# A decoder layer: query spread by blocks, a reordered start, and self-attention scores tiled by rows

**Trace summary.** The page is one execution under the profiler, slowest core; times in us unless marked ns, Lnnn a source line. Parts: engine busy times, 40 slices in busy tenths (PEclk is TensorE's granted clock), DMA queues, the critical chain, the costliest instruction groups (busy, mean ns, idle before and its releaser), DMA issues.

```text
span 679.6 us, 12918 instructions
## 1 busy us (share of the span) xinstructions
PE 591.6 (87%) x3856; PEld 306.8 (45%) x3856; DVE 442.2 (65%) x717; ACT 303.8 (45%) x641; POOL 424.9 (63%) x394
## 2 busy tenths in 40 slices
PE   4863988699999999998999999999999899986965
PEld 4331644353544554464456354455446444433322
DVE  2711796378776887489658867588758966745451
ACT  1330144335644374346534564337444744563450
POOL 5002027558965886598776896488659877789300
PEclk9895889799999999999989999999999999997896
DMA  8567630353116510481018311661048101100000
GB/s 310 211 210 245 236 119 18 78 210 166 43 29 228 211 44 1 115 323 57 17 42 271 154 43 31 225 215 43 1 130 333 32 15 47 43 9 1 22 1 14
DMA packets 31410, 77.22 MB, mean 114 GB/s; under 512 B 11378, under 2 KB 25042, under 8 KB 28915
## 3 DMA queue, kind: packets, MB, share of 16 engines
q1 hardware_dynamic: 31186, 75.36, 33.1%
q10 hardware_dynamic: 160, 1.05, 0.4%
HBM read 58.66 MB, written 2.88 MB: 91 GB/s over the span
## 4 chain that ended last, share of the span: by engine, by line
PE 62%; DVE 12%; issue 7%; POOL 6%; ACT 5%; SPq 3%; DMA 3%; POOLq 0%; ACTq 0%; DVEq 0%
PE st_ps L649 11%; PE mx_ps L677 10%; PE pv_ps L664 9%; POOL acc L1096 5%; PE mi_ps L459 4%; PE mi_ps L466 4%; PE mi_ps L453 4%; PE mi_ps L512 4%; SPq L371 3%; PE mi_ps L631 2%; DVE mx_p L1020 2%; DVE sm L982 2%; PE mi_ps L537 2%; DMA b_eff<-acc 2%; PE mi_ps L635 2%
## 5 line engine op out<-in xcount | busy, mean ns | idle before, releaser
L1096 POOL TENSOR_TENSOR acc<-acc,p_ring 125x448 f32<-125x448 f32 x300 | 359.8, 1199 | 49.2 <-ACT p_ring L833 23.5
L1020 DVE TENSOR_REDUCE mx_p<-mx_ps 128x1 f32<-128x500 f32 x336 | 210.7, 669 | 101.7 <-PE mx_ps L677 100.6
L833 ACT ACTIVATE p_ring<-st_ps 125x448 f32<-125x448 f32 x384 | 189.7, 544 | 171.4 <-PE st_ps L649 164.4
L649 PE MATMUL st_ps<-q_st,c_st 98*125 98x448 f32 x384 | 155.3, 432 | 13.4 <-ACT p_ring L833 7.7
L677 PE MATMUL mx_ps<-c_st,q_st 96*128 96x500 f32 x336 | 139.4, 446 | 14.9 <-DMA q_st<-q_hl 11.2
L649 PEld LDWEIGHTS st_ps<-q_st,c_st 98*125 98x125 f32 x384 | 68.7, 191 | 117.1 <-ACT p_ring L833 88.2
L1104 POOL TENSOR_TENSOR rstd<-mv,eps_col 128x1 f32<-128x1 f32 x24 | 4.6, 192 | 153.2 <-DVE mv L894 153.2
L664 PE MATMUL pv_ps<-p_ring,c_nat 125*32 125x448 f32 x768 | 94.4, 564 | 1.0 <-ACT p_ring L833 0.9
L677 PEld LDWEIGHTS mx_ps<-c_st,q_st 96*128 96x128 f32 x336 | 63.2, 196 | 41.4 <-issue 20.6
L1096 POOL TENSOR_TENSOR acc<-p_ring 125x448 f32<-125x448 f32 x30 | 36.6, 1221 | 27.3 <-ACT p_ring L833 27.3
L466 PE MATMUL mi_ps<-ctx_sb,wkv_sb 128*32 128x375 f32 x512 | 48.1, 496 | 0.7 <-DVE p L943 0.7
(11 more groups left out here) (111 smaller groups left out, 671.0 us busy)
## 6 DMA issues: line engine op xcount, KB each, us to landing
ctx_sb<-in_ctx_t SPq DMA_DIRECT2D x16, 3000.0 KB, 11.1
c_st<-ct_hl SPq DMA_DIRECT2D x192, 46.9 KB, 2.0
q_st<-q_hl SPq DMA_DIRECT2D x96, 56.0 KB, 2.0
x_sb<-in_x SPq DMA_DIRECT2D x16, 112.0 KB
out_y<-x3n SPq DMA_DIRECT2D x16, 112.0 KB
wq_sb<-in_wq SPq DMA_DIRECT2D x2, 512.0 KB, 4.4
ctx_sb<-in_lora_a SPq DMA_DIRECT2D x1, 1024.0 KB, 6.8
ctx_sb<-in_lora_b SPq DMA_DIRECT2D x1, 1024.0 KB, 8.7
```

Source lines behind the costliest of these rows:

```text
L649: mm(st_ps[unit % STB][0:KC, 0:HALF], c_st[:, b % 4, t * KT + k * KC:t * KT + (k + 1) * KC], q_st[:, b // 2 % 2, b % 2, half * HALF:(half ...
L833: act.activation(p_ring[:, unit % PR, :], st_ps[unit % STB][0:KC, 0:HALF], ACT.Exp, scale=float(L) ** -0.5).then_inc(exp_done, 1)
L1020: ve.tensor_reduce(mx_p[:, p:p + 1], mx_ps[unit % MXB][:, 0:KP], AX.X, ALU.max).then_inc(red_done, 1)
L1096: po.tensor_tensor(dst, first, p_ring[:, unit % PR, :].rearrange("p (h s) -> p h s", s=S), ALU.add).then_inc(acc_done, 1)
```

**Old kernel.**

| what | value |
|---|---|
| median time | 679.4 us |
| the profiled execution: time / span | 681.57 us / 679.6 us |
| TensorE (PE) busy | 591.6 us, 87% |
| VectorE (DVE) busy | 442.2 us, 65% |
| GpSimd (POOL) busy | 424.9 us, 63% |
| ScalarE (ACT) busy | 303.8 us, 45% |
| mean granted TensorE clock | 0.947 |
| in the start: memset of `x_sb` ahead of the first load | 0.91 us |
| in the start: gap of ScalarE's first copy (at 8.63 us, chain) | 1.28 us |
| in the start: first transposes of pair 0 begin | 7.45 us |

**Computes.**

```python
x = x + attn(layernorm(x))                 # causal, 32 query heads of 16, 8 key heads
x = x + cross(layernorm(x), ctx)           # 16 heads
x = x + ffn(layernorm(x))                  # LoRA factors mixed by a gate per pair

# attn:  q = x @ wq; k = x @ wk; v = x @ wv
#        softmax(q k^T / 4, causal) v, then @ wo
# cross: C_kv = ctx @ Wkv_d                               (1500 x 32)
#        q = ((x @ Wq_d) @ W_qk) as 16 heads of 32
#        softmax(q C_kv^T / sqrt(32)) (C_kv @ Wv_u)
# ffn:   A_eff[p] = sum_n gate[p, n] lora_A[n]; B_eff[p] likewise
#        x @ kernel + bias + (x @ A_eff) @ B_eff + (x @ A_s) @ B_s
```

**Patch.**

- `spread_q` is split into four blocks of heads, each with a semaphore of its own. In the loop blocks 0 and 1 are issued after `H` and blocks 2 and 3 after the maxima's transpose `MT` of the second sequence; a row maximum waits for its own block. For pair 0 the sync queue and ScalarE's queue issue half of the spreads each, and the wait for the LoRA factors in DRAM (`eff_out`) stands later.
- The loads of the start are reordered: `x` comes padded to 64 rows in one DMA without a memset before it, the context of sequence 0 ahead of the LoRA tables, the context of sequence 1 early, since the LoRA tables have other buffers. The eight LoRA products are put between the steps from the softmax to the cross query. TensorE does eight matmuls on `ident` first, and ScalarE an exponential on one column.
- The self-attention scores `S0` to `S3` become `SA` and `SB`. The upper and the lower 64 contracted rows are multiplied by themselves, each with the keys of 4 groups, into a bank each.
- `STEPS` and `PIECES_IN` are changed: where the maxima stand among the steps, `SN1` ahead of `AS`, `SB` ahead of the first softmax.

```diff
-IDENT_MADE, MASKS_MADE, PADS_MADE, ALL_MADE = 2, 6, 10, 12
-
-
-PIECES_IN = [3, 2, 4, 3, 0, 0, 0, 3, 4, 1, 3, 0]
+IDENT_MADE, MASKS_MADE, PADS_MADE, CST_MADE, ALL_MADE = 2, 6, 10, 11, 12
+
+
+Q_BLOCKS = {0: (0,), 1: (1,), 3: (2,), 5: (3,)}
+
+PIECES_IN = [3, 2, 4, 0, 0, 0, 0, 3, 4, 0, 3, 0]
 
 
...
     [("Ah", "a"), ("M", 2), ("L0", "n"), ("M", 1), ("A", "a"), ("AS", "a"), ("N0", "n")],
     [("CT", "a"), ("M", 1), ("T1", "n")],
     [("K", "n"), ("M", 1), ("Qh", "n"), ("M", 3), ("Q1", "n")],
-    [("M", 1), ("S0", "n"), ("S1", "n"), ("S2", "n"), ("S3", "n"), ("SM0", "n"), ("NM", "m"), ("SM1", "n")],
+    [("WA", "n"), ("M", 1), ("SA", "n"), ("M", 2), ("WB", "n"), ("M", 1), ("NM", "m"), ("SB", "n"), ("SM0", "n"),
+     ("SM1", "n")],
     [("SE0", "n"), ("Ah", "b"), ("MT", "m"), ("A", "b"), ("SE1", "n"), ("V", "n"), ("SN0", "n")],
-    [("CT", "b"), ("AS", "b"), ("SN1", "n")],
+    [("CT", "b"), ("SN1", "n"), ("AS", "b")],
     [("P0", "n"), ("M", 1), ("P1", "n"), ("M", 1), ("P2", "n"), ("P3", "n"), ("XC", "f"), ("M", 1)],
     [("O1", "n"), ("M", 3), ("Y", "f")],
     [("DN", "f"), ("Wh", "n"), ("M", 1), ("W1", "n"), ("M", 1), ("DT", "f"), ("N1", "n")],
-    [("YT", "f"), ("T2", "n"), ("M", 2), ("CQ", "n"), ("H", "n"), ("N2", "f")],
+    [("YT", "f"), ("M", 1), ("T2", "n"), ("M", 1), ("CQ", "n"), ("M", 1), ("H", "n"), ("N2", "f")],
     [("NM", "o"), ("T3", "f")],
     [("MT", "o"), ("F1", "f"), ("Fh", "f"), ("F2", "f")],
 ]
 
 BANK = {"Ah": (1, 0), "A": (1, 0), "CT": (1, 0), "MT": (0, 1), "T1": 1, "K": 1, "Qh": 0, "Q1": 0,
-        "S0": 1, "S1": 0, "S2": 1, "S3": 0, "V": 0, "P0": 1, "P1": 0, "P2": 1, "P3": 0, "O1": 0, "Y": 1,
+        "SA": (0, 1), "SB": (0, 1), "V": 0, "P0": 1, "P1": 0, "P2": 1, "P3": 0, "O1": 0, "Y": 1,
         "DN": 1, "Wh": 0, "W1": 0, "DT": 1, "YT": 1, "T2": 0, "CQ": 0, "H": 1, "T3": 0,
         "F1": 0, "Fh": 1, "F2": 1}
...
-        khat = sb("khat", [128, 2, G, S])
+        khat = sb("khat", [128, 2, G // 2, S])
         vhat = sb("vhat", [128, 2, G // 2, 2 * HD])
...
 
         pool_c = sem("pool_c", 0)
...
+            if n == 0 and name in ("Ah", "A"):
+                return mx_ps[MXB - 1]
             b = BANK[name]
             return mi_ps[b[n % 2] if isinstance(b, tuple) else b]
+
+        def spread_first_q(dma, part, dst, t):
+
+            dma(q_st[dst:dst + L, 0, :, t * 4 * S:(t + 1) * 4 * S].bitcast(F32),
+                q_hl[t * L:(t + 1) * L, part, :, :].bitcast(F32)).then_inc(q_in[0][t], 16)
 
         def lora_bank(q):
...
-            def spread_q(n):
-
-                for part, dst in ((0, 0), (0, L), (1, 2 * L)):
-                    if dst == 0:
-                        sp.wait_ge(qh_hi, due(qh_hi, n + 1))
-                    if part == 1:
-                        sp.wait_ge(qh_lo, due(qh_lo, n + 1))
-                    for t in range(4):
+            def spread_q(n, blocks):
+
+                sp.wait_ge(qh_hi, due(qh_hi, n + 1))
+                sp.wait_ge(qh_lo, due(qh_lo, n + 1))
+                for t in blocks:
+                    for part, dst in ((0, 0), (0, L), (1, 2 * L)):
                         dma(q_st[dst:dst + L, n % 2, :, t * 4 * S:(t + 1) * 4 * S].bitcast(F32),
-                            q_hl[t * L:(t + 1) * L, part, :, :].bitcast(F32)).then_inc(q_in[n % 2], 16)
+                            q_hl[t * L:(t + 1) * L, part, :, :].bitcast(F32)).then_inc(q_in[n % 2][t], 16)
 
             def spread_m(b):
...
-            sp.wait_ge(dve_c, due(dve_c, 1))
             load_x(0)
+            dma(wk_sb[:, :, :], wk.rearrange("(c p) n -> p c n", p=128)).then_inc(w_attn, 16)
             for c in range(2):
                 dma(wq_sb[:, 2 * c:2 * c + 2, :], wq[c * 256:(c + 1) * 256, :].rearrange("(c p) n -> p c n", p=128))\
                     .then_inc(w_attn, 16)
-            dma(wk_sb[:, :, :], wk.rearrange("(c p) n -> p c n", p=128)).then_inc(w_attn, 16)
             dma(wv_sb[:, :, :], wv.rearrange("(c p) n -> p c n", p=128)).then_inc(w_attn, 16)
             dma(wkv_sb[:, :, :], wkv_d.rearrange("(p c) n -> p c n", c=CH)).then_inc(w_latent, 16)
-            for k in range(2):
-                dma(lora_raw[k], (lora_a, lora_b)[k].rearrange("n (e f) r -> (n e) (f r)", e=8)).then_inc(raw_in, 16)
+            load_ctx(0)
             dma(g8[:, :], gate_t).then_inc(raw_in, 16)
...
@@ -407,21 +421,27 @@
                 dma(wvu_sb[t * L:(t + 1) * L, :], wv_u).then_inc(w_cross, 16)
             spread_ct(0)
 
-            sp.wait_ge(lora_ps, due(lora_ps, 8))
-            load_ctx(1)
+            sp.wait_ge(qh_hi, due(qh_hi, 1))
+            for t in range(2):
+                spread_first_q(dma, 0, 0, t)
+            sp.wait_ge(qh_lo, due(qh_lo, 1))
+            spread_first_q(dma, 1, 2 * L, 0)
+            for t in range(2, 4):
+                spread_first_q(dma, 0, 0, t)
+            spread_first_q(dma, 1, 2 * L, 2)
+
+            sp.wait_ge(lora_ps, due(lora_ps, 4))
             dma(kern_sb[:, :, :], kern.rearrange("(c p) n -> p c n", p=128)).then_inc(w_ffn, 16)
-
...
             sp.wait_ge(pool_c, due(pool_c, PADS_MADE))
             dma(a_sb[:, :, RANK:2 * RANK], lora_as.rearrange("(c p) r -> p c r", p=128)).then_inc(w_ffn, 16)
             dma(b_sb[RANK:2 * RANK, :], lora_bs).then_inc(w_ffn, 16)
 
             dma(b_sb[2 * RANK:2 * RANK + 1, :], bias).then_inc(y_out, 16)
-            sp.wait_ge(eff_out, due(eff_out, 32))
-            spread_q(0)
 
             def body(i):
                 if 2 * i + 2 < B:
-                    load_x(i + 1)
+                    if i:
+                        load_x(i + 1)
                     load_ctx(2 * i + 2)
                 for g in range(2 * GROUPS):
...
                             load_ab(n)
                         elif name == "H":
-                            spread_q(n)
+                            spread_q(n, (0, 1))
                         elif name == "F2":
                             store_y(n)
+                if i == 0:
+                    sp.wait_ge(eff_out, due(eff_out, 32))
 
             run_bodies(sp, at, body)
...
+                if name == "WA":
+
+                    pe.wait_ge(q1_sb, due(q1_sb, n + 1))
+
+                    pe.wait_ge(k_sb, due(k_sb, 2 * n + 2))
+                if name == "WB":
+
+                    pe.wait_ge(s1_sb, due(s1_sb, 4 * n + 2))
                 if name not in BANK:
                     return
...
-                elif name in ("S0", "S1", "S2", "S3"):
-                    r = int(name[1])
-                    if r == 0:
-                        pe.wait_ge(q1_sb, due(q1_sb, n + 1))
-
-                        pe.wait_ge(k_sb, due(k_sb, 2 * n + 2))
-                    if r >= 2:
-
-                        pe.wait_ge(s1_sb, due(s1_sb, 4 * n + r - 1))
-                    for b in range(2):
-                        last = mm(o[b * SLOT:(b + 1) * SLOT, 0:G * S], qt[:, r, b * SLOT:(b + 1) * SLOT],
-                                  khat[:, b, :, :].rearrange("p g k -> p (g k)"), start=True, stop=True)
+                elif name in ("SA", "SB"):
+                    for j in range(2):
+                        r = 2 * (name == "SB") + j
+                        for half in range(2):
+                            rows = slice(half * 64, (half + 1) * 64)
+                            for b in range(2):
+                                last = mm(mi_ps[half][b * SLOT:(b + 1) * SLOT, j * 4 * S:(j + 1) * 4 * S],
+                                          qt[rows, r, b * SLOT:(b + 1) * SLOT],
+                                          khat[rows, b, :, :].rearrange("p g k -> p (g k)"), start=True, stop=True)
                 elif name in ("P0", "P1", "P2", "P3"):
                     r = int(name[1])
...
-                    pe.wait_ge(q_in[b // 2 % 2], due(q_in[b // 2 % 2], 16 * 12 * (b // 4 + 1)))
+                if b % 2 == 0 and k == 0:
+                    for t in Q_BLOCKS.get(j, ()):
+                        pe.wait_ge(q_in[b // 2 % 2][t], due(q_in[b // 2 % 2][t], 16 * 3 * (b // 4 + 1)))
 
                 if b * PIECES + p >= MXB:
...
-                pe.wait_ge(raw_in, due(raw_in, 16 * 3))
-                pe.wait_ge(dve_c, due(dve_c, 4))
+                pe.wait_ge(gk_done, due(gk_done, 1))
                 for q in range(since, until):
 
                     if q >= 6:
                         pe.wait_ge(lora_sb, due(lora_sb, q - 5))
+                    part, k = (q // 4, q % 4) if q < 7 else (2, 0)
                     mm(lora_bank(q)[0:64, :], gkron[:, :, :].rearrange("p i e -> p (i e)"),
-                       lora_raw[q // 4][:, q % 4 * 512:(q % 4 + 1) * 512], start=True, stop=True)\
+                       lora_raw[part][:, k * 512:(k + 1) * 512], start=True, stop=True)\
                         .then_inc(lora_ps, 1)
 
             pe.wait_ge(pool_c, due(pool_c, IDENT_MADE))
+            for _ in range(8):
+                mm(mx_ps[0][:, 0:128], ident[:, :], ident[:, :], start=True, stop=True)
             step("T1", 0)
```

(151 more changed lines are left out.)

**Predicted.** The prediction took the start to be bound by a serial chain and the steady part by TensorE. From 679.4 us it took 16 for the start, 2 for the clock and 11 for the loop: 650 us, range 640 to 661.

**Outcome.** The kernel now needs 1.5% less time.

The changed kernel takes 669.51 us (median of 4 runs, 666.51 to 669.94) against 679.33 us: a ratio of 0.9849, 95% interval 0.9815 to 0.9882, so about 10 us faster: clear of the noise, but less than the 2% from which a difference is called faster here. The profiled execution took 669.94 us, its span is 667.8 us. That of the kernel before has 679.6, so the two traces differ by 11.8 us, the medians by 9.8.

The account below looks back on a forecast made before the run.

Parts of the forecast that it names:

- The end of the wait for the LoRA factors and the spread by blocks: Start: the first row maximum waits for three spreads from two queues instead of twelve from one, 6 us less.
- An earlier query: Start: 7 us from LoRA products and copies moved under other waits, 3 us at the head.
- Clock given back: TensorE's granted clock, fallen to 0.50 in the idle stretch from 55 to 65 us, recovers with a shorter gap: 2 us.
- The row halves run side by side: Self-attention scores: each matmul streams half the columns, four run where two did, 1.7 us less than 3.42 a pair.
- TensorE's time is nearly the span's: Steady part, TensorE busy 75.48 of 80 us: score savings shorten the span, 12 us for seven pairs, 11 kept.
- New waits between the reordered steps: Loop: waits from the new order reduce the scores' 12 us saving to 11.
- The way to slower: Loop: row halves run serially, later spread behind maxima's transpose stalls TensorE 3.5 us in seven bodies: 685 us; slower 0.03.

**Why the prediction was wrong, and where it was right.**

The forecast was 650 us, from 16 us less in the start, 2 us of clock and 11 us in the loop. The change measured 669.5 us against 679.3. **The main cause: only the start became shorter, by 13.0 us (first row maximum at 51.70 us, before 64.66), and everything behind it became 1.2 us longer (616.1 us, before 614.9), because the row-tiled scores, 1.44 us a pair shorter on TensorE, made a body without a jump only 0.9 us shorter (72.19, before 73.05), and each of the loop's two jumps back now costs 2.6 to 2.7 us.** The loop holds two bodies and goes round three times, so two stretches from body to body hold a jump back. They take 74.89 and 74.81 us; before, a jump cost about half a microsecond. That is some 4 of the 12 us by which the rest of the run fell short of the forecast. With the jumps taken out of both kernels the changed one runs at 0.973 of the original instead of 0.985 (8 us), and the kernel before at 0.996 (3 us). The traces place 5.0 of the 8 us in the two bodies with a jump, and of the 3 us only about 1 at the jumps.

Point by point:

- **The end of the wait for the LoRA factors and the spread by blocks** was to give 6 us. Right: the query is complete at 48.92 us (54.79 before), and the first maximum follows 2.8 us later instead of 9.9, so 7.1 us.
- **An earlier query** was to give 10 us: 7 from LoRA work that leaves the chain and 3 at the head. It gave 5.9 (54.79 - 48.92). This is the first mis-sized term. At the head ScalarE's copy of the first queries begins at 16.09 us instead of 17.41, only 1.3 us earlier, since TensorE then waited 2.9 us for the last attention weight. The first two LoRA products stand ahead of the transposes whose softmax rows were ready at 29.4 us, and held them for 3.60 us, the granted clock being 0.72 from 24 to 36 us; the last product and its copy stand between the query's own steps for another 1.6 us.
- **Clock given back**, 2 us: not seen. The first body after the start ran at 0.88 (0.87 before), and the stretch between the output steps of the last two pairs at 0.82 (0.87 before), where it grew by 0.8 us.
- **The row halves run side by side**: right in kind, a little less than half. 3.42 us of scores a pair became 1.98, so 1.44 us less where 1.7 was forecast. The Trainium skill, "TensorE: Matmul & The Clock Gate", section "Part 3: Packing small matmuls — row/col tiling", says that matmuls in tiles of different rows and columns run at the same time. The trace agrees: 16 matmuls of about 350 ns each pass in 0.99 us.
- **TensorE's time is nearly the span's**, so 1.7 us a pair for seven pairs: this is the step that failed most. 94% busy (75.48 of 80 us) did not mean that a microsecond off TensorE is one off the span. The second half of the scores can't start before VectorE has emptied the two PSUM banks of the first, which takes it 1.16 us. With the tiling alone on the kernel before, TensorE waited 1.35 us a pair between the halves, and the kernel took 682.9 us against 679.9. With the new order the wait is 0.71 us, and a body without a jump takes 72.19 us where it took 73.05: 0.9 us of 1.44. Putting the scores back over all rows cost the changed kernel 0.9%, or 6 us of the 11, and its bodies without a jump took 73.12 to 73.60 us. So the new order without the tiling is no gain on the 72.78 to 73.09 us of before, the tiling with the old order is a small one (72.84 us), and only together do they give the 0.9 us.
- **New waits between the reordered steps** were given 1 us. Beside the tiling the order brought no loss: with the old order the changed kernel was 1.0% slower. The loss is at the jump, which the prediction did not look at. From the last matmul of the output step to the next latents it takes TensorE 6.1 to 6.2 us at a jump where it took 4.1 to 4.5, with a gap of 1.1 us in the middle of eight matmuls that are otherwise issued without a pause; in a straight program it takes 3.5 us.
- **The way to slower** that was feared, a spread queued behind the maxima's transpose that stalls TensorE, has its cause reversed. With all twelve spreads ahead of the maxima's row, the row left 4.9 us after its transpose and TensorE waited 1.1 to 2.9 us a body: 686.5 us, 1.2% slower than the kernel before. The later half behind the transpose is what avoids this.

The ledger of the two traces: the start 13.0 us instead of 16, and 2 for the clock; the rest -1.2 instead of 11. Of these 12 us some 5 are missing in the bodies (0.9 instead of 1.6 us in each of seven), some 4 at the jumps; most of the other 3 are missing ahead of the first output step and behind the sixth, and their cause is open.

What stays open: why the gap at the jump appears. It stood in both kernels with the longer TensorE program and the split spread (the changed one, and the same with the old order: 0.8 to 1.3 us at four jumps). It was absent with the split spread and the shorter program (4.2 us from the output step to the next latents), and with the longer program and the old spread (4.1 us, at the one jump without a long wait). The traces point to the fetching of instructions, without proving it. The profile lists the DMA transfers that bring instructions. In every kernel with the loop, two such transfers of 16 KB begin 3.1 to 4.3 us apart at each jump; in the two straight programs, from 120 to 580 us, no two begin within 8 us. At the four gaps the second one lands 0.2 to 0.5 us before TensorE stops, and TensorE goes on 1.3 to 1.6 us after the landing. But the kernels without the gap have this pair of transfers too. Whether the spreads slow the fetch was not tried. The runs without jumps also drop the instructions that compute addresses and wait counts from the loop's register (11,212 instructions in all, 13,207 with the loop); these cost the changed kernel nothing in a body without a jump (72.15 us, against 72.19), but the kernel before 0.4 to 0.6 us.

**What to carry to other kernels.**

A microsecond taken from the busiest engine counts only as far as the engine next to it keeps pace in that very stretch: here two score tiles made in 0.99 us met 1.16 us of VectorE work, and part of the saving came through only once other matmuls stood between the halves. When work is reordered, follow each issuing queue too: a small transfer behind twelve larger ones sets the time although every engine has slack. And compare bodies with a jump against bodies without one before trusting a steady-state sum; a straight program, one number changed, took 8 us off the changed kernel, nearly as much again as the whole change.

**What was not expected of the hardware.**

- A jump back of the loop delays TensorE by about half a microsecond before the change (from the marker to the next latents 4.13 us, and 4.50 less a wait of 0.59, against 3.54 to 3.84) and by 2.6 to 2.7 us after it (6.13 and 6.22 us, against 3.54). The Trainium skill, "Advanced Engine Details and Errata", section "Control Flow Timing", states about 51 ns for a branch and 108 ns for a compare with a branch. The measurement decides: at this place a pass through the jump costs TensorE far more than that.
- The gap comes not at the first instruction behind the jump but after six of eight matmuls of the first sum, and at both jumps at the same one, also with the old order.
- A wait costs twice when it is long enough. After the 3.54 us wait at a jump, in the kernel with the tiling alone, the granted clock was 0.71 in those 11 us, between its levels of 1.2 and 2.4 GHz, and from the marker to the next latents it took 9.58 us instead of 3.54, so 2.5 us more than the wait itself.
